# Gathers of a graph kernel that wait for VectorE's addition two chunks in front

**Profile.** The page is one execution under the profiler, slowest core; times in us unless marked ns, Lnnn a source line. Parts: engine busy times, 40 slices in busy tenths (PEclk is TensorE's granted clock), DMA queues, the critical chain, the costliest instruction groups (busy, mean ns, idle before and its releaser), DMA issues.

```text
span 2107.5 us, 45175 instructions
## 1 busy us (share of the span) xinstructions
PE 1254.2 (60%) x11423; PEld 1134.8 (54%) x11423; DVE 1277.8 (61%) x7378; ACT 1376.5 (65%) x3900; POOL 1574.6 (75%) x1670
## 2 busy tenths in 40 slices
PE   7776655566555665656655566465556555656555
PEld 6675545555555554555554455455555445545445
DVE  3786656566556665666665566565566555656555
ACT  3697666666666665666666666666666666666665
POOL 7777777777777777777777777777777777777774
PEclk8576565656556566565666656666666666666665
DMA  7333333333333332333333333333333333332331
GB/s 246 93 100 88 84 80 87 88 88 87 77 87 87 88 87 77 87 88 88 87 82 82 87 87 88 81 83 87 87 88 87 78 87 87 87 86 78 87 88 44
DMA packets 169471, 187.26 MB, mean 89 GB/s; under 512 B 126146, under 2 KB 126358, under 8 KB 169315
## 3 DMA queue, kind: packets, MB, share of 16 engines
q0 software_dynamic: 53152, 107.98, 19.9%
q1 hardware_dynamic: 114897, 76.96, 12.9%
q10 hardware_dynamic: 1266, 0.93, 0.1%
HBM read 175.64 MB, written 10.07 MB: 88 GB/s over the span
## 4 chain that ended last, share of the span: by engine, by line
POOL 68%; issue 24%; PE 5%; DVE 1%; DMA 1%; POOLq 1%; ACT 0%; ACTq 0%; DVEq 0%
POOL got L632 68%; PE ps_acc L991 2%; PE ps_hd L945 1%; DMA weight<-in_dst 1%; PE ps_hot L930 0%; POOLq L630 0%; PE ps_row L898 0%; PE ps_spare L898 0%; PE ps_hd L884 0%; PE ps_row L957 0%; PE ps_spare L894 0%; ACT weight L777 0%; POOLq L363 0%; PE ps_acc L1007 0%; ACT hotT L730 0%
## 5 line engine op out<-in xcount | busy, mean ns | idle before, releaser
L632 POOL DMA_INDIRECT got<-table,src_i x1631 | 1544.5, 947 | 497.5 <-issue 496.2
L991 PE MATMUL ps_acc<-got,weight 128*128 128x65 f32 x3322 | 599.1, 336 | 6.2 <-ACT weight L777 5.9
L991 PEld LDWEIGHTS ps_acc<-got,weight 128*128 128x128 f32 x3322 | 556.3, 251 | 56.0 <-issue 32.0
L747 ACT ACTIVATE edge<-edge 128x256 f32<-128x256 f32 (+1 forms) x444 | 176.5, 399 | 625.2 <-DVE edge L1233 624.4
L1233 DVE TENSOR_TENSOR edge<-edge,got 128x256 f32<-128x256 f32 (+1 forms) x444 | 183.0, 412 | 600.6 <-DMA got<-table,src_i 523.8
L777 ACT ACTIVATE weight<-hot,arg 128x128 f32<-128x128 bf16 x1661 | 507.4, 386 | 42.3 <-DVE arg L1288 27.9
L957 PE MATMUL ps_row<-ident,part_max 128*1 128x128 f32 x222 | 64.3, 392 | 756.9 <-issue 752.9
L957 PEld LDWEIGHTS ps_row<-ident,part_max 128*1 128x1 f32 x222 | 12.7, 81 | 770.4 <-issue 770.4
L945 PEld LDWEIGHTS ps_hd<-h,hotT 128*128 128x128 bf16 x4983 | 292.7, 135 | 1.2 <-ACT hotT L730 1.2
L945 PE MATMUL ps_hd<-h,hotT 128*128 128x64 bf16 x4983 | 288.5, 243 | 0.9 <-DVE h L1213 0.9
L1244 DVE CUSTOM_DVE_ANT_0 edge<-edge,ps_hd 128x64 f32<-128x64 f32 x1661 | 265.9, 214 | 6.0 <-issue 5.6
(11 more groups left out here) (134 smaller groups left out, 1335.5 us busy)
## 6 DMA issues: line engine op xcount, KB each, us to landing
edge<-in_edge_attr SPq DMA_DIRECT2D x110, 480.0 KB
got<-table,src_i POOLq DMA_INDIRECT x1631, 2.5
table<-hx SPq DMA_DIRECT2D x12, 512.0 KB
hw<-table SPq DMA_DIRECT2D x111, 32.0 KB
xw<-in_x SPq DMA_DIRECT2D x111, 32.0 KB
out<-y_out SPq DMA_DIRECT2D x111, 32.0 KB
x_piece<-in_x SPq DMA_DIRECT2D x3, 768.0 KB, 5.9
row_i<-in_dst SPq DMA_DIRECT2D x110, 1.0 KB
```

Source lines behind the costliest of these rows:

```text
L632: pool.indirect_dma_start(got[b.four][:, g, 0:2 * D], None, table, bass.IndirectOffsetOnAxis(ap=src_i[b.four][:, g:g + 1], axis=0))\
L747: act.activation(edge[b.two][:, a:z, :], edge[b.two][:, a:z, :], ACT.Tanh).then_inc(tanh_done[c], 1)
L991: last = pe.matmul(a_sum, weight[:, g, :], got[b.four][:, g, D:2 * D + 1], start=(g == 0), stop=(g == tiles(b) - 1))
```

**Starting point.**

| what | before |
|---|---|
| median of 3 runs | 2110.3 us |
| the profiled execution, its own time | 2109.24 us |
| its span in the profile | 2107.5 us |
| GpSimd (POOL) busy | 1574.6 us, 75% |
| ScalarE (ACT) busy | 1376.5 us, 65% |
| VectorE (DVE) busy | 1277.8 us, 61% |
| TensorE (PE) busy | 1254.2 us, 60% |
| chain that ended last | POOL 68%, issue 24%, PE 5% |

**Task.**

```python
h_trans = features @ Watt_w.T + Watt_b
h_src = h_trans[src]
h_dst = h_trans[dst]
e_raw = jnp.sum(h_dst * jnp.tanh(h_src + e_r), axis=-1, keepdims=True)
e_ij = leaky_relu(e_raw * (1.0 / out_dim ** 0.5))
max_score = segment_max(e_ij, dst)
exp_e = jnp.exp(e_ij - max_score[dst])
alpha = exp_e / (segment_sum(exp_e, dst)[dst] + 1e-09)
h_neigh = segment_sum(features[src] * alpha, dst)
h_out = leaky_relu((features + h_neigh) @ W1_w.T + W1_b + ((features * h_neigh) @ W2_w.T + W2_b))
out = _layernorm(x + h_out)
```

**Patch.** From the 25th block on, GpSimd waits before each chunk's gathers until VectorE's addition of the chunk two in front is done: for the third and fourth chunk that of the same block's first and second, for the first and second that of the third and fourth of the block before. The count waited for is in two more registers for each block. GpSimd's loop of 25 turns becomes two loops, of 5 turns without and 20 turns with these waits. No other engine's program is changed.

```diff
+    FREE_TURNS = 6
+    LEAD = 2
...
-            def gather(third, before, prev, b, nxt, ahead, far):
-                if not exists(b) or not follows(b, 2):
-                    return
+            def gather(b, paced):
                 freed, loaded = b.n - (BUFS - 1), (b.fours + 1) * 16
                 if not b.known:
                     freed, loaded = pool.to_reg(freed), pool.to_reg(loaded)
                     pool.wait_ge(consts, 5)
                 pool.wait_ge(src_in[b.four], loaded)
+                if paced:
+                    before_this, this = b.n, b.n + 1
+                    if not b.known:
+                        before_this, this = pool.to_reg(before_this), pool.to_reg(this)
                 for c in range(NC):
                     if c % 2 == 0 and follows(b, BUFS):
 
                         pool.wait_ge(consts, 5)
                         pool.wait_ge(summed[c // 2], freed)
+                    if paced:
+
+                        pool.wait_ge(consts, 5)
+                        pool.wait_ge(added[(c - LEAD) % NC], this if c >= LEAD else before_this)
                     for g in chunks(b)[c]:
                         pool.indirect_dma_start(got[b.four][:, g, 0:2 * D], None, table,
...
+            def gather_all():
+
+                def turn(t, k, paced):
+                    gather(at_block(t, k), paced)
+
+                for k in range(2, BUFS):
+                    turn(0, k, False)
+                with pool.Fori(1, FREE_TURNS) as t:
+                    for k in range(BUFS):
+                        turn(t, k, False)
+                with pool.Fori(FREE_TURNS, TURNS) as t:
+                    for k in range(BUFS):
+                        turn(t, k, True)
+                for k in range(TURNS * BUFS, WINDOWS):
+                    turn(0, k, True)
+
             with pool.Else():
                 pool.wait_ge(table_out, 16 * (len(STEPS) + 1))
-                pipeline(pool, gather)
+                gather_all()
```

**Effect.** Run time went up by 1.3%.

The changed kernel took 2138.88 us (median of 6 runs, 2136.64 to 2140.17) against 2110.37 us of the kernel before: ratio 1.0134, 95% interval 1.0121 to 1.0147. It is 28.5 us slower; 22 us had been forecast, and the time lies in the range.

The account below looks back on a forecast made before the run. The prediction took GpSimd's unbroken gathers to bound the kernel. Late additions (about 0.65 us) plus a handover (0.3 to 0.6 us) gave 20 x 1.1 = 22 us, so 2132 us, with a range of 2119 to 2156.

Parts of the forecast that it names:

- GpSimd bounds the kernel, and nothing can be won: On GpSimd: 1631 gathers with their gaps fill 2042 of 2107.5 us; the change removes and shortens none; faster had chance 0.04.
- The waits themselves and the register loads hide behind a running gather: On GpSimd's queue: register loads and extra wait instructions should hide behind the 0.94 us of a running gather.
- The other new waits, but for the third chunk's behind the turn, have 1.6 us or more of slack: Waits before gathers, other than those held behind VectorE's loop turn: slack of 1.6 us or more.
- The fourth chunk's gathers are held in 20 steps by the lateness of the second addition, 0.65 us in the mean: Last chunk's first gather, behind VectorE's loop turn: second addition ends 0.5 to 1.0 us late, about 0.65 mean, 20 steps.
- A handover of 0.3 to 0.6 us: From VectorE to GpSimd at each held gather: 0.3 to 0.6 us, estimated from the 0.30 us gap between gathers.
- The third chunk's wait costs little: Third chunk's gathers behind VectorE's loop turn: this wait lacks the others' slack of 1.6 us or more, but costs little.
- It would end not slower if a late addition cost nothing, and at 2165 us if GpSimd's own turn of its loop were uncovered: Alternative ends: 2110 us if GpSimd's starts ran far behind its waits; 2165 us if waits uncovered 2 to 3 us turns.

**Why the prediction was right: a late addition costs an engine without slack its lateness and the handover.**

The main cause of the 28.5 us is this. GpSimd issues one gather each 1.25 us, one right behind the other, and sets the end; its waits on VectorE are met in time except in the step behind VectorE's loop turn (where it goes back to the start of its loop), at which VectorE stands still for about 3.1 us. In 20 such steps the new waits held the gathers by 1.41 us each, 28.3 us in the trace: the addition ended some 0.65 us after the time at which the gather would have started, and the gather started 0.77 us behind the addition's end, which is called the handover here. With a loop of eight blocks for VectorE alone, which turns at 9 of these places, the kernel took 2123.2 us, 13.5 us over the kernel before: 9 x 1.41 is 12.7.

Point by point:

- GpSimd bounds the kernel, and nothing can be won. Right. The gathers took 1543.3 us with the waits and 1544.5 us without, and 28.3 us of holds came out as 28.5 us at the end.
- The waits themselves and the register loads hide behind a running gather. Right. With all of them in place and each wait moved to the addition three chunks in front, the kernel took 2109.4 us against 2109.7 of the kernel before.
- The other new waits, but for the third chunk's behind the turn, have 1.6 us or more of slack. Right in what followed, as no gather was held outside the 20 steps, but too generous for the fourth chunk's wait in ordinary steps. In the kernel before, 16 of the 66 ordinary steps from the 25th block on (the short last block left out) gave it less, down to 1.16 us; the first and second chunks' had 1.85 us or more. The slack has to cover the handover too, 0.77 us, and did.
- The fourth chunk's gathers are held in 20 steps by the lateness of the second addition, 0.65 us in the mean. Right: in the kernel before, that addition ended 0.66 us in the mean after the gather's start at these 20 places (0.26 to 0.99 us, where 0.5 to 1.0 had been said). One wait alone in each turn, that of the fourth chunk in the turn's first block, made the kernel take 2140.2 us, which is the whole loss.
- A handover of 0.3 to 0.6 us. This term was mis-sized, and it is why 22 us were forecast and not 28. At each of the 20 holds of a fourth chunk the gather started 0.77 us behind the end of the addition, at each of a third chunk 0.80 us. With it the sum is 20 x (0.65 + 0.77) = 28.4 us. The 0.30 us gap between two gathers was no measure for it: in that gap the waits have long been met.
- The third chunk's wait costs little. Right beside the fourth's: it held its gather by 0.37 us in the mean, but nothing came on top, since the fourth chunk's start is set by the second addition whatever the third did. It takes some of the fourth chunk's hold ahead: 0.37 + 1.05 us in place of about 1.41. By itself it is not cheap: with the fourth chunk's wait left out the kernel took 2122.1 us, 12.4 us over the kernel before, 7.7 us of it holds and 4.7 us longer gathers.
- It would end not slower if a late addition cost nothing, and at 2165 us if GpSimd's own turn of its loop were uncovered. Neither happened: the late additions cost 28.3 us, and outside the 40 holds no gather started more than 0.33 us behind the end of the one before, at GpSimd's own turn or elsewhere.

VectorE's wait for landed gathers grew from 523.8 to 553.5 us: its ordinary additions follow the gathers, so a hold shifts both engines, and the next turn makes it late again by the same amount.

That the turn stalls agrees with the Trainium skill, "Runtime: NRT & Kernel Launch", section "Instruction fetch mechanics": a taken branch to a target outside the engine's small window of loaded instructions has to fetch them before it goes on. This case's traces show VectorE idle about 3.1 us (73.8 us at 24 places) once in each turn, and 11 times for 35.2 us with turns twice as long. They don't show the fetch itself, so that this is what fills the 3.1 us is not shown here.

**What to carry to other kernels.**

A wait put on the engine that sets the end must be met by the slowest step of its partner and not by the usual one: here three steps in four left 1.16 us of slack or more, enough for the 0.77 us of handover, but in every fourth the partner stands still for 3.1 us first, and it alone set the price. Count the slack from the end of the awaited instruction and take the handover off it, measured where the waiting engine really stands idle. Moving each wait to an addition one chunk, five microseconds, earlier made the same number of waits free.

**What the runs showed of the hardware.**

- From the end of an addition on VectorE to the start of the indirect gather that waits for it: 0.77 us behind a block's second addition and 0.80 us behind its first, at 20 holds each, against 0.30 us between two gathers whose waits are met.
- VectorE's loop turn: about 3.1 us idle with four blocks in a turn (73.8 us at 24 places); with eight, 3.2 us (35.2 us at 11 places). GpSimd's turn shows no idle time between gathers beyond the usual 0.30 us, with the waits or without.
- A gather takes 0.94 us, but some take up to 1.25. Without the fourth chunk's wait, 62 took over 0.97 us in place of 33, mostly those that run while VectorE catches up behind its turn, for 4.7 us in all. An addition of VectorE overlaps 60 of these 62, but also 381 of those with the usual time, so the cause is open. The Trainium skill, "SBUF — State Buffer", section "SBUF: two separate sides", says that VectorE and GpSimd share a pair of ports which one of them takes for a whole instruction: VectorE with an operation in a two-port performance mode, or with one that has two SBUF inputs, the latter only against a GpSimd operation that reads SBUF. No run here tells whether the longer gathers come from that.
